# Cutting long two-operand VectorE instructions into pieces in both mixing stages

**Trace summary.** How to read it: one execution, slowest core, us unless ns; L and a number is a source line. 1 busy time by engine, 2 the same in 40 slices (tenths; PEclk the granted TensorE clock), 3 DMA queues, 4 the chain that set the end, 5 groups by cost and what they waited for, 6 DMA issues and landing times. The chain is left out here.

```text
span 3311.5 us, 37700 instructions
## 1 busy us (share of the span) xinstructions
PE 2574.6 (78%) x10245; PEld 1551.2 (47%) x10245; DVE 1882.3 (57%) x3740; ACT 1095.6 (33%) x3040; POOL 1790.6 (54%) x1707
## 2 busy tenths in 40 slices
PE   0854556887469686999989999989996787765993
PEld 0321222333247543565646565655554676443662
DVE  3448876777577412677666667666667786310001
ACT  0310001443023132545444444444442366331220
POOL 0248886777520014677777777777774442114333
PEclk9975556888679888999999999999996899787997
DMA  2224543666300035566666666566663000105653
GB/s 89 77 83 149 165 159 128 198 202 214 104 22 1 21 119 149 183 187 201 193 190 189 197 189 204 175 201 198 190 205 105 10 1 1 66 16 164 198 174 122
DMA packets 213805, 450.31 MB, mean 136 GB/s; under 512 B 47581, under 2 KB 131513, under 8 KB 209032
## 3 DMA queue, kind: packets, MB, share of 16 engines
q0 software_dynamic: 94720, 276.02, 28.5%
q1 hardware_dynamic: 114748, 168.13, 14.8%
q10 hardware_dynamic: 4160, 4.10, 0.4%
HBM read 304.71 MB, written 143.32 MB: 135 GB/s over the span
## 5 line engine op out<-in xcount | busy, mean ns | idle before, releaser
L2176 PE MATMUL ZU<-M,XNT 128*125 128x512 f32 x1600 | 759.1, 598 | 1.2 <-ACT M L2269 1.2
L397 POOL DMA_INDIRECT G<-support,SRC x416 | 483.2, 1162 | 196.2 <-issue 110.2
L2176 PEld LDWEIGHTS ZU<-M,XNT 128*125 128x125 f32 x1600 | 299.1, 190 | 223.9 <-issue 202.1
L1916 POOL DMA_INDIRECT kv<-keys_and_values,SRC x272 | 305.6, 1123 | 82.9 <-issue 82.9
L2283 ACT ACTIVATE squares<-ZU 125x256 f32<-125x256 f32 x400 | 153.4, 383 | 542.3 <-PE ZU L2176 542.1
L1909 POOL DMA_INDIRECT X<-queries,DST x208 | 233.5, 1123 | 109.1 <-issue 62.8
L1909 POOL DMA_INDIRECT q<-queries,DST x208 | 239.3, 1151 | 68.8 <-issue 63.0
L420 DVE SCALAR_TENSOR_TENSOR G<-G,SAME 128x256 f32<-128x256 f32 x416 | 202.2, 486 | 105.6 <-DMA G<-support,SRC 75.2
L2219 PE MATMUL UP<-KO,PQT 128*125 128x257 f32 x800 | 215.2, 392 | 49.5 <-DVE ACC L2359 49.0
L665 PE MATMUL PS<-PHIBUF,QKV 125*32 125x512 f32 x400 | 92.2, 1013 | 184.6 <-DVEq L369 184.6
L2187 PE MATMUL AP<-PHI,XN 125*128 125x256 f32 x800 | 205.8, 379 | 0.0
(11 more groups left out here) (430 smaller groups left out, 5025.5 us busy)
## 6 DMA issues: line engine op xcount, KB each, us to landing
running_sums<-G SPq DMA_DIRECT2D x104, 512.0 KB, 3.2
running_sums<-kv SPq DMA_DIRECT2D x34, 1088.0 KB
running_sums<-X SPq DMA_DIRECT2D x18, 1088.0 KB
G<-support,SRC POOLq DMA_INDIRECT x416
keys_and_values<-OUT SPq DMA_DIRECT2D x25, 253.9 KB
kv<-keys_and_values,SRC POOLq DMA_INDIRECT x272, 3.7
rows_by_expert<-zeros SPq DMA_DIRECT2D x8, 500.0 KB
XR<-rows_by_expert SPq DMA_DIRECT2D x8, 500.0 KB
```

Source lines behind the costliest of these rows:

```text
L397: self.nc.gpsimd.indirect_dma_start(out=self.G[:, t, :], out_offset=None, in_=self.table, in_offset=bass.IndirectOffsetOnAxis(ap=self.k.SR ...
L1916: gather(out=self.KV[n % 3][:, t, :], out_offset=None, in_=k.keyval, in_offset=bass.IndirectOffsetOnAxis(ap=k.SRC[:, edge:edge + 1], axis= ...
L2176: ins = nc.tensor.matmul(ZU[0:P, g % 3, :], XNT[:, c, n * P:n * P + P], M[g // T % 3][:, c, :], start=(c == 0), stop=(c == KC - 1))
```

**Timings so far.**

| | us |
|---|---|
| time before, median of 3 (range) | 3320.13 (3314.43 to 3324.71) |
| profiled execution | 3313.33 |
| span of the profile | 3311.5 |
| TensorE busy | 2574.6 (78%) |
| VectorE busy | 1882.3 (57%) |
| GpSimd busy | 1790.6 (54%) |
| ScalarE busy | 1095.6 (33%) |

**Computes.**

```python
# layer 0, mixing: 8 heads of 32 columns
qn = _normalize(q) * (scale * temperature)
kn = _normalize(k) * scale
vN = v1 / N
kv_mod = jnp.einsum('bhni,bhnj,bhne->bhije', kn, kn, vN)
kv = jnp.einsum('bhnd,bhne->bhde', kn, vN)
...
# layer 1, graph: 50000 edges + 3125 loops, 8 heads
scores = jnp.einsum('ehd,ehd->eh', Q[dst], K[src]) * SCALE
attn_max = jnp.zeros((n, H), scores.dtype).at[dst].max(scores)
w = jnp.exp(scores - attn_max[dst])
attn_sum = jnp.zeros((n, H), w.dtype).at[dst].add(w)
w = w / (attn_sum[dst] + 1e-08)
msg = V[src] * w[:, :, None]
out = jnp.zeros((n, H, D), msg.dtype).at[dst].add(msg)
```

**Modification.** Instructions of VectorE that read two operands from SBUF and are longer than 544 columns are issued as several shorter ones over the same data, with the same arithmetic. In layer 0 the features (2176 columns) become four of 544; the additions of the bias, the squares and the scaling of keys and queries (1280 or 1024 columns) become five or four of 256. In layer 1 the product of queries and keys (2048 columns) becomes four of 512, and the weighting of the values (2112 columns) four of 528. The signal that values are ready is now given by the drain behind the last piece.

```diff
 def features(v, U, PHI, phi_ready):
-    once = U[:, :, 1:1 + DH].unsqueeze(2).to_broadcast([P, 4, 17, DH])
-    own = U[:, :, 1:1 + DH]
-    shifted = bass.AP(own.tensor, own.offset, [list(own.ap[0]), list(own.ap[1]), [1, 17], [1, DH]])
-    v.tensor_tensor(PHI[:].rearrange("p h (o i) -> p h o i", i=DH), once, shifted, ALU.mult)
+    for j in range(4):
+        own = U[:, j, 1:1 + DH]
+        shifted = bass.AP(own.tensor, own.offset, [list(own.ap[0]), [1, 17], [1, DH]])
+        v.tensor_tensor(PHI[:, j, :].rearrange("p (o i) -> p o i", i=DH), own.unsqueeze(1).to_broadcast([P, 17, DH]), shifted,
+                        ALU.mult)
     v.drain().then_inc(phi_ready, 1)
...
-                    v.tensor_tensor(raw.rearrange("p (b h) d -> p b (h d)", b=nt), k.QKV[:, lo:lo + nt, at:at + D],
-                                    s0.bias[:, at:at + D].unsqueeze(1).to_broadcast([P, nt, D]), ALU.add)
+                    for b in range(nt):
+                        v.tensor_tensor(raw[:, b * H:b * H + H, :].rearrange("p h d -> p (h d)"), k.QKV[:, lo + b, at:at + D],
+                                        s0.bias[:, at:at + D], ALU.add)
                     v.drain()
-                    v.tensor_tensor(out, raw, raw, ALU.mult)
+                    for b in range(0, m, H):
+                        v.tensor_tensor(out[:, b:b + H, :], raw[:, b:b + H, :], raw[:, b:b + H, :], ALU.mult)
...
-                    v.tensor_tensor(out, RAW[:, 0:m, :], bcast(nr, DH), ALU.mult)
+                    for b in range(0, m, H):
+                        v.tensor_tensor(out[:, b:b + H, :], RAW[:, b:b + H, :], bcast(nr[:, b:b + H], DH), ALU.mult)
...
-                    vals = k.QKV[:, i * B:(i + 1) * B, 2 * D:3 * D]
-                    v.tensor_tensor(vals, vals, s0.bias[:, 2 * D:3 * D].unsqueeze(1).to_broadcast([P, B, D]), ALU.add
-                                    ).then_inc(v_ready, 1)
-                    v.drain()
+                    for n in range(i * B, (i + 1) * B):
+                        v.tensor_tensor(values(n, 0, D), values(n, 0, D), s0.bias[:, 2 * D:3 * D], ALU.add)
+                    v.drain().then_inc(v_ready, 1)
...
-            v.tensor_tensor(Q, Q, KV[:, :, 0:D], ALU.mult)
+            for t in range(0, CW1, 2):
+                v.tensor_tensor(Q[:, t:t + 2, :], Q[:, t:t + 2, :], KV[:, t:t + 2, 0:D], ALU.mult)
             v.drain()
...
             r = R.rearrange("p t (h e) -> p t h e", e=V1)
-            v.tensor_tensor(r, r, self.E[:, :, 1:S1].rearrange("p h t -> p t h").unsqueeze(3).to_broadcast([EP, CW1, H, V1]),
-                            ALU.mult)
+            weight = self.E[:, :, 1:S1].rearrange("p h t -> p t h")
+            for t in range(0, CW1, 2):
+                v.tensor_tensor(r[:, t:t + 2], r[:, t:t + 2], weight[:, t:t + 2, :].unsqueeze(3).to_broadcast([EP, 2, H, V1]), ALU.mult)
             v.drain()
```

**Effect.** Change in run time: -2.7%.

The changed kernel takes 3229.55 us (median of 4 runs, 3227.5 to 3231.56) against 3318.64 us for the kernel before on the same chip: a ratio of 0.973, 95% interval 0.9713 to 0.9747. It is 89 us faster; the prediction was 3264 us with a range down to 3240, so the gain is larger than the range allowed. One two-operand instruction of more than 544 columns was left whole in the changed kernel: a 640-column product of the keys, run five times, at 0.82 us each.

What follows compares the result with a forecast made beforehand. Held gathers keep GpSimd nearly full; once relieved, VectorE was to bound layer 0's key phase and TensorE layer 1. The sum was 3320 - 20 - 36 = 3264 us, range 3240 to 3296.

Steps and rivals of the forecast that it cites:

- A held gather waits for the end of the current instruction, and the hold is passed on at the border of two: GpSimd gathers under two-operand VectorE instructions: with borders every 0.6 us, a held one loses about 0.3 us, not 1 to 2.
- A further piece costs VectorE 0.08 us, 18 us in the key phase: Split VectorE instructions: each extra piece adds about 0.08 us, 18 us in layer 0's keys and 25 us in layer 1.
- Key phase of layer 0: about 30 of 81 us of holding stay, some waits stay, 20 us gained: Layer 0 keys: GpSimd needs 280 us, VectorE sets the pace, its 47.5 us gather wait goes, pieces cost 18: 20 gained.
- Query half of layer 0: nothing: Layer 0 queries: gathers are hardly held there, so splitting gains nothing.
- Layer 1: TensorE is busy for 1141 us, idle for 48.8; 36 of these come back: Layer 1: TensorE becomes the limit, and 36 us of its 48.8 us wait for VectorE's additions are regained.
- the 90 counted on: Layer 1: 90 us less gather time on GpSimd, out of 149 us above the unheld minimum.

**Why the change won more than was predicted.**

The main cause of the 89 us: GpSimd, which issues one gather per edge column, had next to no time to spare in both mixing stages (with 0.30 us of issue per gather it was occupied for 331 of 333 us in the key phase and for 1160 of 1190 in layer 1), and up to 2.2 us of a gather's time was waiting for a long VectorE instruction with two SBUF operands to end. Cut into pieces, the mean gather went from 1.16 to 0.98 us in layer 0 and from 1.13 to 0.98 in layer 1, GpSimd ran ahead, and the pace was then set by VectorE in the key phase and by TensorE in layer 1. Splitting the layer 1 instructions alone took the kernel from 3324 to 3256 us. Leaving out 208 of the 832 gathers of layer 1, with nothing split and the remaining ones held as long as before, took it to 3259: what counted was GpSimd's time for gathers, not the length of VectorE's instructions as such.

The Trainium skill, page "SBUF — State Buffer", section "SBUF: two separate sides", says that VectorE and GpSimd share a port pair as an exclusive lock, held for the whole instruction by a VectorE operation with two SBUF inputs, when the GpSimd operation is one that reads SBUF. The traces agree on that side: a gather begun 0.44 us into a 2.43 us product lasted 2.80 us.

```profile
423.04 2.43 DVE L368 TENSOR_TENSOR PHIBUF<-KEYBUF 125x2176 f32<-125x2176 f32 x1
...
423.48 2.80 POOL L397 DMA_INDIRECT G<-support,SRC  x1 [0.30 <-issue]
```

By the same section a GpSimd operation holds the pair for its whole length too; the traces do not bear that out for gathers, as VectorE's 640-column product begun in the middle of a gather took its normal 0.82 us.

Point by point:

- "A held gather waits for the end of the current instruction, and the hold is passed on at the border of two": right. It is why pieces back to back, with no pause between them, helped at all: the longest gather of layer 0 went from 3.13 to 1.50 us.
- "A further piece costs VectorE 0.08 us, 18 us in the key phase": the size was right, the reading was not. VectorE's busy time there rose by 16 us, and with eight feature pieces by 15 more, which the phase took in full: 0.07 us a piece. But the 0.08 us were how far one instruction overlaps the next, which is no price. In the same two instructions 640 columns more cost 0.67 us (1.49 against 0.82), so about 0.15 us of each are not columns, and 0.15 less the overlap of 0.08 is the 0.07 paid. That overlap and price are nearly equal is luck.
- "Key phase of layer 0: about 30 of 81 us of holding stay, some waits stay, 20 us gained": a term that was mis-sized. Only 7 us stayed (201.2 us for 205 gathers of 0.946), VectorE's 47.5 us of waiting for gathered rows went to nothing, and 28 us were gained. The estimate spread gathers evenly over the pieces. In truth GpSimd and VectorE start together after each sum, and the next gather, 1.25 us later, comes close to a border both with pieces of 0.64 us (two of them) and with pieces of 1.28 us. With two pieces per long instruction the holding was 7 us again.
- "Query half of layer 0: nothing": close. It lost 2 us.
- "Layer 1: TensorE is busy for 1141 us, idle for 48.8; 36 of these come back": the step that failed most. The path was right (late gathers, late additions, TensorE idle), and 44 of the 49 us came back; no reason had been given for the 13 that were to stay. It was not GpSimd's greater relief that brought them: with two pieces per instruction GpSimd's time fell by 81 us rather than 125, less than the 90 counted on, and TensorE's wait still went to 4.1 us. The larger miss is that the busy time was taken for a floor, which it is not: 17 us more came from the matmuls themselves (1163 us busy in the slots before, 1146 after, for the same matmuls). 44 + 17 = 61, which is what the slots became shorter by.

The lines for that last term, from the timeline of the kernel before:

```profile
1693.19 0.94 POOL L1916 DMA_INDIRECT kv<-keys_and_values,SRC  x1 [0.30 <-issue]
...
1701.85 2.29 DVE L1947 TENSOR_TENSOR q<-q,kv 128x2048 f32<-128x2048 f32 x1 [9.75 <-DMA kv<-keys_and_values,SRC]
...
1704.46 0.48 DVE L2359 SCALAR_TENSOR_TENSOR ACC<-UP,rz,ACC 125x256 f32<-125x256 f32 x1
...
1705.09 2.05 PE L2219 MATMUL UP<-KO,PQT 128*125 128x257 f32 x4 [7.31 <-DVE ACC L2359]
...
1706.93 2.86 PE L2176 MATMUL ZU<-M,XNT 128*125 128x512 f32 x4
...
1709.85 1.03 PE L2219 MATMUL UP<-KO,PQT 128*125 128x257 f32 x4
```

and the granted clock around it:

```profile
1705.00:1709.00 4.00, 3.91 (x7) 2.48 (x8) 3.78 (x8) 0.00 (x0) 2.84 (x3) 0.51 0.40 113
1709.00:1712.00 3.00, 3.00 (x11) 1.67 (x10) 1.61 (x7) 1.51 (x5) 2.37 (x3) 1.00 0.69 200
```

VectorE stands 9.75 us for gathered rows, the addition that TensorE needs comes behind it, and TensorE stands 7.31 us. Its next four matmuls take 2.05 us and the same four 5 us later 1.03: the granted clock was 0.51, the 1.2 GHz level, for 4 us after the wait, and 1.00 again from 1709. Such a wait of TensorE costs itself and the slow matmuls behind it, and those stand as busy time in a profile. The Trainium skill, page "TensorE: Matmul & The Clock Gate", section "Part 1: The HAM clock gate", has the gate pass fewer pulses when TensorE has not been busy of late; the trace agrees with that. In the slots of the kernel before this happened seven times, at waits of 4.5 to 9.4 us (43 of the 49 us), and TensorE did 30 us of its work at the low level; waits of up to 1.3 us did not bring the clock down. After the change the clock was never low in the slots.

The same lines show what "late" is made of: the last gather of the step was issued at 1693.19 and its rows were usable only at 1701.85. Part of the lateness is the landing. Before each of the seven long waits the last gather of the step had ended 5.2 to 7.7 us before its rows were usable, against 2.7 to 3.6 us in 12 of the 14 other steps in which VectorE waited over 0.5 us for rows. In those times the DMA engines were busy for 87 to 98%, beside 69% before a short wait:

```profile
1690.00:1702.00 12.00, 7.79 (x28) 4.24 (x26) 1.91 (x6) 5.37 (x17) 8.95 (x11) 1.00 0.95 296
2287.00:2298.00 11.00, 11.00 (x40) 6.26 (x39) 6.81 (x11) 6.83 (x23) 8.86 (x8) 1.00 0.69 189
```

So the long waits took two things: a GpSimd without a lead, and a slow landing. The change took away the first. In the kernel after, the last gather of every step had ended at least 11.9 us before VectorE began the product, and VectorE never waited for rows there. No run removed the slow landings while GpSimd's gathers stayed late, so what they are worth alone is not shown.

**What to carry to other kernels.**

Where GpSimd's gathers run without a gap, look at their longest durations beside VectorE's two-operand instructions: what they take over their own minimum is time to be had by cutting those instructions, down to where another engine sets the pace and no further. Here two pieces were enough (3214.6 us); four or five gave 3229.6 and eight 3241.5. In the key phase, where VectorE sets the pace, each further piece costs about 0.07 us of the kernel's time; not all of the 15 us between two pieces and four or five are explained by that. And when a long wait of TensorE is to go, add to its length the matmuls behind it that ran at the lower clock.

**What the runs showed of the hardware.**

Of VectorE's long instructions only those with two SBUF operands held a gather. In the two mixing stages of the kernel before, 154 gathers began under one of the three instructions of over 2000 columns with two SBUF operands, and 150 of them were held; 77 began under a reduction of 2048 columns, and none took over 0.96 us; nor were the 32 held that began under an addition of 256 columns with one of its operands in PSUM. Copies of 64 columns, with one operand, held a few gathers by about 0.05 us in both kernels. A reduction in the kernel after:

```profile
1820.20 2.28 DVE L1954 TENSOR_REDUCE scores<-X 128x64 f32<-128x2048 f32 x1
1821.26 0.95 POOL L1919 DMA_INDIRECT kv<-keys_and_values,SRC  x1 [0.30 <-issue]
```

In layer 1, where gathers meet the instructions at any point, the held time over the slots (GpSimd's busy time less 815 times the shortest usual gather of that profile) was 152 us with instructions of 2.3 us, 69 with pieces of 1.2, 27 with pieces of 0.7 and 31 with pieces of 0.4. A gather that starts within 0.05 us after the instruction can pass: the one at 471.92 against 471.89 above did, and so did four of five such gathers under long instructions of the kernel before, while the fifth, 0.03 us after its instruction, took 3.15 us. All that started 0.08 to 0.14 us after a long instruction with two SBUF operands there were held to its end, as in the timeline of the kernel before:

```profile
436.29 2.43 DVE L368 TENSOR_TENSOR PHIBUF<-KEYBUF 125x2176 f32<-125x2176 f32 x1
436.40 3.13 POOL L397 DMA_INDIRECT G<-support,SRC  x1 [0.30 <-DVEq L422]
```
